# First rows sent ahead to features and additions, second gate logits from the heads' outputs, counting by prefix sums

**Profile.** How to read it: one execution, slowest core, us unless ns; L and a number is a source line. 1 busy time by engine, 2 the same in 40 slices (tenths; PEclk the granted TensorE clock), 3 DMA queues, 4 the chain that set the end, 5 groups by cost and what they waited for, 6 DMA issues and landing times.

```text
span 613.4 us, 12530 instructions
## 1 busy us (share of the span) xinstructions
PE 514.6 (84%) x4798; PEld 389.5 (63%) x4798; DVE 349.4 (57%) x651; ACT 317.8 (52%) x331; POOL 254.0 (41%) x162
## 2 busy tenths in 40 slices
PE   7678967967987679798889999998398897999994
PEld 6344534534554335643778999997354786999993
DVE  3989679787976983678553434334856540111114
ACT  1999999999999999236320110110120422222230
POOL 2999678787875973303244000006111140000005
PEclk9899989998998999999969999999599778999998
DMA  8500100020007940750614347386400014645113
GB/s 301 235 2 2 43 28 1 2 69 2 1 1 247 373 137 1 322 219 2 250 61 152 128 176 288 142 299 238 151 1 2 2 61 131 239 180 190 42 36 103
DMA packets 25075, 74.54 MB, mean 122 GB/s; under 512 B 1984, under 2 KB 19904, under 8 KB 22208
## 3 DMA queue, kind: packets, MB, share of 16 engines
q0 software_dynamic: 3840, 44.13, 19.0%
q1 hardware_dynamic: 17440, 25.97, 12.3%
q10 hardware_dynamic: 3744, 3.74, 1.8%
HBM read 57.57 MB, written 16.25 MB: 120 GB/s over the span
## 4 chain that ended last, share of the span: by engine, by line
PE 47%; POOL 16%; DVE 12%; ACT 10%; issue 10%; DMA 4%; DVEq 0%; SPq 0%; POOLq 0%; ACTq 0%
PE bank L1077 10%; PE bank L1114 6%; POOL arena_a L397 6%; PE bank L1102 6%; PE bank L1093 6%; POOL arena_s L397 5%; ACT arena_a L532 5%; PE bank L803 4%; ACT arena_s L532 4%; DVE arena_s L1331 3%; PE bank L754 2%; PE bank L720 2%; DMA arena_b<-expert_out,rid 2%; PE bank L943 1%; PE bank L1154 1%
## 5 line engine op out<-in xcount | busy, mean ns | idle before, releaser
L532 ACT ACTIVATE arena_s<-arena_s 128x4096 f32<-128x4096 f32 x32 | 114.3, 3616 | 0.0
L532 ACT ACTIVATE arena_a<-arena_a 128x4096 f32<-128x4096 f32 x31 | 110.5, 3616 | 0.0
L1331 DVE TENSOR_TENSOR arena_s<-bank,arena_c 128x2048 f32<-128x2048 f32 x64 | 91.6, 1482 | 20.3 <-PE bank L803 20.3
L1331 DVE TENSOR_TENSOR arena_a<-bank,arena_c 128x2048 f32<-128x2048 f32 x64 | 91.3, 1481 | 13.5 <-PE bank L803 13.4
L397 POOL TENSOR_TENSOR arena_s<-arena_b,arena_c 128x1536 f32<-128x1536 f32 x32 | 88.1, 2762 | 24.9 <-PE bank L803 24.9
L803 PE MATMUL bank<-arena_a,wz 128*32 128x256 f32 x1024 | 67.3, 410 | 36.5 <-ACT arena_a L532 22.2
L397 POOL TENSOR_TENSOR arena_a<-arena_b,arena_c 128x1536 f32<-128x1536 f32 x32 | 88.0, 2762 | 18.3 <-PE bank L803 16.4
L1518 DVE COPY arena_c<-bank 128x256 f32<-128x256 f32 x26 | 11.0, 424 | 117.9 <-PE bank L1056 116.5
L803 PEld LDWEIGHTS bank<-arena_a,wz 128*32 128x32 f32 x1024 | 34.7, 117 | 67.7 <-ACT arena_a L532 31.5
L373 POOL TENSOR_TENSOR token<-mhalf 128x1 f32<-128x1 f32 x14 | 2.8, 203 | 168.8 <-DVE arena_c L1532 123.7
L803 PE MATMUL bank<-arena_s,wz 128*32 128x256 f32 x1024 | 60.8, 381 | 13.0 <-ACT arena_s L532 13.0
(11 more groups left out here) (261 smaller groups left out, 830.3 us busy)
## 6 DMA issues: line engine op xcount, KB each, us to landing
arena_s<-e_in POOLq DMA_DIRECT2D x4, 2694.0 KB, 10.9
arena_a<-e_in POOLq DMA_DIRECT2D x4, 2694.0 KB, 10.3
arena_s<-e_in POOLq DMA_DIRECT2D x4, 2180.0 KB, 9.0
arena_a<-e_in POOLq DMA_DIRECT2D x4, 2180.0 KB, 8.9
expert_rows<-zeros SPq DMA_DIRECT2D x2, 2560.0 KB, 16.4
expert_out<-zeros SPq DMA_DIRECT2D x2, 2560.0 KB, 20.3
arena_c<-ws_in SPq DMA_DIRECT2D x4, 1024.0 KB, 5.7
expert_out<-arena_c ACTq DMA_DIRECT2D x24, 128.0 KB, 1.7
```

The costliest lines, as they stand in the source:

```text
L532: act.activation(hj, hj, ACT.Tanh).then_inc(sem("h_tanh"), 1)
L1331: ins = dve.tensor_tensor(h[:, b2, xs], bc(text, 1, nx), bc(features(p, jj, b2, xs, slice(0, KT)), 3, T), ALU.add)
```

**Timings so far.**

| | before |
|---|---|
| time, median of 3 (lowest to highest) | 618.53 us (617.72 to 619.33) |
| profiled execution, its own time | 615.17 us |
| span of the profiled execution | 613.4 us |
| mean granted TensorE clock in it | 0.943 |
| busy PE / DVE / ACT / POOL | 514.6 / 349.4 / 317.8 / 254.0 us |

**Task.**

```python
# sublayer 1 (L0_xattn): 64 x 256 sums of 256 values for each of 8 batches, tanh of each
txt_proj = einsum('btd,de->bte', ctx, Ws)
feat_proj = einsum('bfd,de->bfe', layernorm(x), W)
h = tanh(txt_proj[:, None, :, :] + feat_proj[:, :, None, :] + b)
rho = einsum('bftd,d->bft', h, w[:, 0])            # then mask, softmax, gates; x = x + ...
# sublayer 2 (L0_attn): softmax attention over blocks of 64 rows, 16 heads; x = x + ...
# sublayers 3 and 6 (L0_ffn, L1_ffn): 8 experts, 2 for each row, of ln = layernorm(x)
logits = ln @ gate_w                               # layer 0 adds gate_b
topv, topi = top_k(logits, 2)
probs = softmax(topv)
for e in range(8):
    we = sum(probs * (topi == e), axis=-1)
    out = out + we[..., None] * expert_e(ln)
# sublayer 4 (L1_xattn): summaries of 16-row windows of ctx, a memory of 64 rows, norms
# sublayer 5 (L1_attn): decay attention, 16 heads, group norm c, then combined @ Wout; x = x + ...
```

**Patch.** Tile 0's feature addition on VectorE moves ahead of the statistics, the mask conversion and the normalization of tiles 1 to 3; these, their transposes and their projection go into the first pairs of the loop. In pair 0 VectorE takes two of the second half's four parts instead of one. The rearranging copies of the first context (`ctxP`) move from ScalarE to GpSimd, ahead of the loop. For the second routing, Wout times the mean-free gate is computed beforehand (`woG`, while the norms before the decay attention run), and the logits are formed from the heads' outputs `oT` and from the rows before that sublayer (`lnT`), so that choosing experts comes before the residual addition. Counting: a scan over the four tiles (`cum`) and one all-ones matmul take the place of four; the tile counts come from one comparison with four steps and a sum; `pick` from the smaller of a row's two numbers by one comparison; the last expert's weights (`last_tile`) and the memory's variance come later in VectorE's order.

```diff
...
-        PHASED = (1, 2, 4, 5, 6, 8)
+        PHASED = (1, 3, 4, 5, 6, 8)
+        def dve_rows(n):
+            return 2 if n == 0 else DVE_X
...
             pool.tensor_tensor(rstd[:, 0:1], veps[:, 0:1], mhalf[:, 0:1], ALU.pow).then_inc(sem("rstd0_ready"), 1)
-            rsqrt(0, rstd[:, 1:], veps[:, 1:], NQ - 1)
+            for b in range(2):
+                pool.wait_ge(sem(f"ctx{b}_in"), 16)
+                for k in range(KT):
+                    pool.tensor_copy(ctxP[:, k, b, :, 0:NWIN].rearrange("p r n -> p n r"),
...
                     pool.wait_ge(sem("feat_ready"), 2)
                 if n >= AHEAD:
                     pool.wait_ge(sem("rho_pair"), n - AHEAD + 1)
-                x = slice(DVE_X, 4)
-                pool.tensor_tensor(pairs_h[n % AHEAD][:, 1, x], bc(txs[:, p % 2], 1, 4 - DVE_X),
+                x = slice(dve_rows(n), 4)
+                pool.tensor_tensor(pairs_h[n % AHEAD][:, 1, x], bc(txs[:, p % 2], 1, 4 - x.start),
                                    bc(features(p, jj, 1, x, slice(0, KT)), 3, T), ALU.add)\
                     .then_inc(sem("h_pool"), 1)
+                if n == 2:
+                    rsqrt(0, rstd[:, 1:], veps[:, 1:], NQ - 1)
...
+            pool.memset(vz[:], 0.0).then_inc(sem("vz_zero"), 1)
...
-            pool.wait_ge(sem("x_ready"), 4)
-            pool.memset(vz[:], 0.0).then_inc(sem("vz_zero"), 1)
...
-            act.wait_ge(sem("tr_ready"), 1)
-            for kt in range(KT):
-                act.activation(lnT[:, kt, P:TOK], bank[kt][:, P:TOK], ACT.Copy).then_inc(sem(f"lnT{kt}_ready"), 1)
-            act.wait_ge(sem("pool_const"), 3)
-            for b in range(2):
-                act.wait_ge(sem(f"ctx{b}_in"), 16)
-            for k in range(KT):
-                ins = act.activation(*phases(0, k), ACT.Copy)
-            ins.then_inc(sem("phase0_ready"), 1)
...
+            act.wait_ge(sem("ro_tr"), 1)
+            act.activation(roT[:].rearrange("p k d -> p (k d)"), bank[6][:], ACT.Copy).then_inc(sem("roT_ready"), 1)
+            act.activation(token2[:], zeros[:, 0:1], ACT.Exp)
+            act.wait_ge(sem("woG_mm"), 1)
+            act.activation(woG[:].rearrange("p k e -> p (k e)"), bank[6][:, 0:KT * E], ACT.Copy)\
+               .then_inc(sem("woG_ready"), 1)
             lnT_half(3)
...
+            def later_rows():
+                pe.wait_ge(sem("ln_ready"), NQ)
+                for q in range(1, NQ):
+                    for kt in range(KT):
+                        ins = pe.transpose(bank[6 + kt][:, q * P:(q + 1) * P], ln[:, q, kt * P:(kt + 1) * P], ident)
+                ins.then_inc(sem("tr_ready"), 1)
+            def later_features():
+                pe.wait_ge(sem("lnTf_ready"), KT)
+                for m in range(KT):
+                    for kt in range(KT):
+                        ins = pe.matmul(bank[2 + m][:, P:TOK], Wf[:, kt, m * P:(m + 1) * P], lnT[:, kt, P:TOK],
+                                        start=(kt == 0), stop=(kt == KT - 1))
+                    ins.then_inc(sem("feat_mm"), 1)
             pe.wait_ge(sem("wz_ready"), 1)
...
+                if n == 2:
+                    later_rows()
+                if n == 5:
+                    later_features()
+                first = 7 if p == 0 else 5
+                if jj in (first, first + 1) and p + 1 < NQ:
...
                     if n == 10:
-                        pe.wait_ge(sem("phase0_ready"), 1)
-                        pe.wait_ge(sem("phase_ready"), (NQ - 1) * KT)
+                        pe.wait_ge(sem("phase_ready"), 2 * KT + (NQ - 1) * KT)
+                        pe.wait_ge(sem("feat_ready"), 2)
...
+            def logits_rows(qs):
+                pe.wait_ge(sem("sc_decay"), 2 * NQ)
+                for q in qs:
+                    for kt in range(KT):
+                        ins = pe.matmul(bank[4][:, q * E:(q + 1) * E], lnT[:, kt, q * P:(q + 1) * P],
+                                        gc[:, kt], start=(kt == 0), stop=(kt == KT - 1))
+                if q == NQ - 1:
+                    ins.then_inc(sem("lg_mm"), 1)
+            def logits_heads(k):
+                pe.wait_ge(sem("woG_ready"), 1)
+                pe.wait_ge(sem("oT_odd1"), k + 1)
+                if k == 1:
+                    pe.wait_ge(sem("oT_ready1"), 1)
+                for q in range(NQ):
+                    ins = pe.matmul(bank[5][:, q * E:(q + 1) * E], oT[:, k, q * P:(q + 1) * P], woG[:, k],
+                                    start=(k == 0 and q == 0), stop=(k == KT - 1), skip_group_check=True)
+                if k == KT - 1:
+                    ins.then_inc(sem("lg_mm"), 1)
+            def gate_fold():
+                ro = R("ro", KT, D)
+                for k in range(KT):
+                    for kd in range(KT):
+                        ins = pe.transpose(bank[6][:, kd * D + k * P:kd * D + (k + 1) * P],
+                                           ro[:, k, kd * P:(kd + 1) * P], ident)
+                ins.then_inc(sem("ro_tr"), 1)
+                warm(4, 5)
+                pe.wait_ge(sem("roT_ready"), 1)
+                for k in range(KT):
+                    for kd in range(KT):
+                        ins = pe.matmul(bank[6][:, k * E:(k + 1) * E], roT[:, kd, k * P:(k + 1) * P], gc[:, kd],
+                                        start=(kd == 0), stop=(kd == KT - 1))
+                ins.then_inc(sem("woG_mm"), 1)
+            def route(l, n):
                 pe.wait_ge(sem("sel"), l + 1)
-                pe.matmul(bank[7][:, 0:(NQ + 1) * E], C("tri"), sel[:].rearrange("p q e -> p (q e)"),
+                pe.matmul(bank[PB[l]][:, 0:E * (NQ + 1)], C("tri"), sel[:].rearrange("p e q -> p (e q)"),
                           start=True, stop=False)
-                for d in range(1, NQ + 1):
-                    ins = pe.matmul(bank[7][:, d * E:(NQ + 1) * E], C("ones"),
-                                    sel[:, 0:NQ + 1 - d, :].rearrange("p q e -> p (q e)"),
-                                    start=False, stop=(d == NQ))
-                ins.then_inc(sem("pos_mm"), 1)
+                pe.wait_ge(sem("cum"), l + 1)
+                pe.matmul(bank[PB[l]][:, 0:E * (NQ + 1)], C("ones"), cum[:].rearrange("p e q -> p (e q)"),
+                          start=False, stop=True).then_inc(sem("pos_mm"), 1)
                 if l == 0:
                     pe.wait_ge(sem("qv_ready"), 2)
                     for q in range(NQ):
                         ins = pe.matmul(bank[MB[q // 2]][:, (q % 2) * D:(q % 2 + 1) * D], ptm[:, q, :],
...
-            warm(24, 5)
+            pe.wait_ge(sem("r_in"), 16)
+            gate_fold()
+            warm(16, 5)
             ln_transpose(3, 4)
...
                 if i == NQ + 2:
                     group_spread(0)
+            logits_rows((0, 1))
             group_sums(1)
             group_spread(1)
+            logits_rows((2, 3))
             out_proj(1, 0, R("ro", KT, D))
+            logits_heads(0)
+            logits_heads(1)
             out_proj(1, 1, R("ro", KT, D))
-            known1 = route(1, 4, 5)
+            known1 = route(1, 5)
...
+                dve.wait_ge(sem("x_in"), 16)
+                for q in range(1, NQ):
+                    ins = dve.bn_stats(bn[:, q, :], x[:, q, :])
+                link(ins)
+                for q in range(1, NQ):
+                    ins = dve.bn_aggr(mv[:, q, :], bn[:, q, :])
+                link(ins)
+                dve.tensor_scalar(veps[:, 1:], mv[:, 1:, 1], LN_EPS, None, ALU.add).then_inc(sem("var_ready"), 1)
+            def later_norm():
+                dve.wait_ge(sem("rstd_ready"), 1)
+                for q in range(1, NQ):
+                    dve.tensor_scalar(ln[:, q, :], x[:, q, :], mv[:, q, 0:1], rstd[:, q:q + 1], ALU.subtract,
+                                      ALU.mult).then_inc(sem("ln_ready"), 1)
+            def later_lnT():
+                dve.wait_ge(sem("tr_ready"), 1)
+                for kt in range(KT):
+                    dve.tensor_copy(lnT[:, kt, P:TOK], bank[6 + kt][:, P:TOK]).then_inc(sem("lnTf_ready"), 1)
+            def later_features():
+                for m in range(KT):
+                    dve.wait_ge(sem("feat_mm"), m + 1)
+                    dve.tensor_scalar(feature_rows(m, slice(1, NQ)), feature_cols(bank[2 + m][:, P:TOK]),
+                                      W("bvec")[:, m:m + 1], None, ALU.add).then_inc(sem("feat_ready"), 1)
+            def convert_mask():
+                dve.wait_ge(sem("mask_in"), 16)
+                link(dve.tensor_scalar(negm[:], mask_sb, -NEG, NEG, ALU.mult, ALU.add))
...
+                    link(dve.scalar_tensor_tensor(out=gc[:], in0=bc(gsum[:, 1, :], 1, KT), scalar=-1.0 / D,
+                                                  in1=V("gw1", KT, 32)[:, :, 0:E], op0=ALU.mult, op1=ALU.add))
+                    link(dve.tensor_scalar(C("tri"), C("tri"), -1.0, None, ALU.add))
+                    link(dve.tensor_scalar(steps[:], C("iota")[:, 0:4], P + 0.35, -0.3, ALU.mult, ALU.add))
```

(139 more changed lines are left out.)

100 lines of the change are left out of this document (45 added, 55 removed).

**Outcome.** New time over old: 1.0094, so slower.

| | before | after |
|---|---|---|
| time, median of 12 (lowest to highest) | 616.24 us (612.32 to 619.33) | 622.41 us (617.49 to 627.64) |
| ratio to before, 95% interval | | 1.0094 (1.0067 to 1.0121) |
| profiled execution, time / span | 615.17 / 613.4 us | 618.47 / 616.7 us |
| first tanh of the pair loop starts | 18.41 us | 12.63 us |
| last softmax of the pair loop starts | 247.37 us | 251.70 us |

Ratios leave out executions more than 1.5% longer than the fastest of the same kernel. The change made the kernel 0.94% slower (5.8 us by the ratio). The first tanh came 5.8 us earlier, as intended, but the loop ended 4.3 us later: from first tanh to last softmax it takes 239.1 us instead of 229.0, so 10 us were lost inside it.

What follows compares the result with a forecast made beforehand. It took ScalarE to bound the pair loop, counting and the scatter the first routing, and a serial chain before scattering the second. Savings of 3 + 1.9 + 4.8 = 9.7 us gave 608.8 us, range 604.5 to 613.5.

Steps and rivals of the forecast that it cites:

- I keep 3 us: Start of the pair loop: first tanh some 6 us earlier, of which 3 us stay after GpSimd feeds the first pairs.
- The strongest way to a slower end: Loop's first pairs: TensorE and GpSimd held, buffers dry, ScalarE stops; lower clock eats routings' gain; about 622 us, slower 0.04.
- First routing: Counting ahead of the scatter: a scan and one matmul replace four matmuls, about four short VectorE operations fall away; 1.9 us.
- the 4.8 us: Second routing: choice runs during the projection's second half, so scattering begins at about 492 instead of 496.69, 4.8 us earlier.

**Why the prediction was wrong.**

The prediction was 608.8 us, 9.7 less than a measured 618.53, as a sum of 3 us at the start of the pair loop, 1.9 us in the first routing and 4.8 us in the second. Measured was a slowdown of 0.94%, with medians of 622.41 against 616.24 us.

**Main cause: VectorE's small SBUF instructions, put beside GpSimd's additions, were held until GpSimd was through.** The change moved the variance, the normalization and the mask conversion of tiles 1 to 3 into the loop, and put three preparations for the routings ahead of pair 8. All are tensor_scalar instructions from SBUF to SBUF, but one, `gc`, which reads two SBUF operands. Before, they ran ahead of GpSimd's first addition, or did not exist. In the loop's first pairs GpSimd adds almost without a pause. An instruction of 0.17 us took 2.68, ending 0.03 us behind GpSimd's addition; three normalizations of 1.06 us together took 5.91. ScalarE, which limits the loop, stood still for 2.81 and 4.29 us for want of VectorE's additions, and 1.7 us more in three later gaps, which went when the preparations moved. With these instructions rewritten so that one input lies in PSUM, and the preparations moved behind the loop, the kernel took 611.52 us, 0.9902 of before (0.9864 to 0.994), against 1.0094 (1.0067 to 1.0121) with them: the holds cost 1.9%, some 11.8 us. That covers the whole slowdown and turns it into a gain. In the profiled executions the loop ends 8.2 us earlier without the holds (243.49 against 251.70).

The Trainium skill ("SBUF — State Buffer", section "Who interferes with whom") says that VectorE and GpSimd share a pair of ports, that tensor_scalar can enter a mode that takes the pair, that an instruction with two SBUF inputs contends with GpSimd's reads, and that the one that comes second is blocked for the other's whole instruction. The traces agree for both kinds: an SBUF tensor_scalar ended with GpSimd's addition, `gc` with its two SBUF inputs took 5.37 us in one run, and with a PSUM input the same sums took 0.16 us while GpSimd added. They go further in one point: a hold can outlast several GpSimd instructions, 8.25 us in one run.

**The step that failed first: the start's "I keep 3 us".** The prediction let the first tanh come some 6 us earlier and gave 3 of them back for the first pairs. The lead was right: the first tanh came at 12.63 us where 12.2 was forecast and 18.41 stood before. The loss was not: from the first tanh to the last softmax the loop took 10 us longer, so it ended 4.3 us later than before instead of 3 earlier. The loss had been sized by GpSimd's own work alone (an addition and a copy against one tanh of a pair). The work moved to VectorE has no term in the sum: that it would take longer beside GpSimd than in the rows before was not asked. Without the holds the 3 us were near: with them away, the kernel with the new start and the one with the old start measured 0.9902 and 0.9958 (0.9928 to 0.9989) of before, some 3.5 us apart, and their loops ended 2.95 us apart, though the two intervals overlap a little.

**Not seen: the preparations.** Three instructions that take 0.56 us together where GpSimd rests were not in the sum. With the old start and the new routings they cost ScalarE 4.67 us in one gap; moving them took that kernel from 1.0037 to 0.9958 of before (618.78 to 615.72 us), and the changed kernel from 1.0094 to 1.0041 (622.41 to 618.97 us). In the profiled execution of the changed kernel they took only about 1.5 us, which fits that it was one of the shorter, 618.47 us beside the median of 622.41.

**The strongest way to a slower end named the right victim and the wrong cause.** It had ScalarE stopping for 6 us more than it gained, because TensorE and GpSimd were held too long and the four buffers ran dry, and a lower granted clock in the routings, at 622 us in all. That 622 was measured is luck. ScalarE did stop, but for VectorE. TensorE's granted clock did fall, to 0.74 between 30 and 50 us, after TensorE had waited 4.5 and 3.7 us for tanhs; it did not cause the gaps. With matmuls of zeros that kept it at 1.00 from 12 to 30 us, the gaps of 2.85 and 4.32 us stayed and the kernel took 623.73 us. In the second routing a lower clock did take part, as told below.

**First routing: right, a little smaller.** 1.9 us were forecast; marking to row numbers went from 4.41 to 2.99 us, a saving of 1.4.

**Second routing: the 4.8 us did not come.** The prediction had the choice of experts run during the projection, and addition, statistics and numbering follow in about 7 us; its own terms put the scatter at 490.9 us, not at the 492 that it used. The choice did come earlier, 11.8 us behind ScalarE's evacuation (its copy out of PSUM that feeds the projection) instead of 15.4. The stretch behind the projection was also right: 7.0 us to the scatter where 12.8 had been, as scattering needs the normalized rows, which hang on the residual. What failed is the projection's own end, which the prediction left where it was. The residual's last addition, which follows it, moved from 7.8 to 13.7 us behind that evacuation, and scattering from 20.57 to 20.67.

Of these 5.85 us, 3.21 are new logits matmuls that now stand between the two halves of the projection, 0.66 those that stand ahead of the first half, and 1.97 the projection itself, 3.61 and 3.63 us for its halves where both together had taken 5.27. An fp32 matmul with 8 columns took about 0.4 us here (16 issued pieces in 3.21 us). All of this ran at a granted clock of 0.50, the lower of its two levels; before, the projection had 0.70 on average, rising to 1.00 in its last part. The logits matmuls of the kernel before, 16 pieces too, took 1.94 us at 1.00, so an estimate from these rows is that the lower clock makes some 3 of the 5.85 us, and the matmuls' place the rest. The prediction forgot that the choice's matmuls run on the projection's engine. With the old start and the preparations moved, both routings together measured 2.6 us (0.9958, interval 0.9928 to 0.9989) where the sum had 6.7.

What stays open: why the clock stayed at 0.50 through the second projection, and where the routings' 2.6 us arise, since the profiled execution of that kernel, 615.82 us, is no shorter than that of the kernel before, 615.17. In the profiled executions the stretch from the loop's last softmax to the first marking took 60.2 us before, 61.3 after the change, and 63.8 and 63.9 us in the two kernels with no holds in the loop. The granted clock 40 to 50 us behind that softmax was 1.00 before, 0.83 after the change and 0.78 in those two; no run tested whether the clock is the reason.

**What to carry to other kernels.**

Before an instruction of VectorE is moved beside running GpSimd work, ask whether it is a tensor_scalar from SBUF to SBUF, or reads two SBUF operands; if so, add at least the rest of GpSimd's instruction to its length, or give it a PSUM operand, or put it where GpSimd rests. A duration read from a row holds only beside the same neighbours. When something is moved off a chain, look which engine then does it, and whether that engine carries the other branch that the next step also waits for.

**What the runs showed of the hardware.**

A hold is not bound to one GpSimd instruction: in the kernel with only the variance and the normalization rewritten, one tensor_scalar asked at 42.67 us and ended at 50.92, with three additions that followed each other until 50.84, while in the changed kernel a normalization got through between a copy and the next addition (1.22 us). GpSimd paid little: an addition that began while the held mask conversion was ending took 3.13 us instead of 2.76. The rewritten kernel took 611.38 to 627.22 us in eight executions; in the longest, the only one profiled, two small instructions were held for 13.6 us together. That holds of other lengths make the spread is likely, but not shown. The same sums with one input in PSUM ran at 0.16 and 0.42 us each beside GpSimd.
